# Twelve query projection jobs moved into the attention units of an eight-core transformer layer

### Which function is being tuned?

```python
q = _rms_norm(x @ Wq.T)          # per head of 128, [16, 8192, 128]
k = _rms_norm(x @ Wk.T)          # 4 heads
v = x @ Wv.T
attn = softmax(q @ k.T / sqrt(128))
y = attn @ v
vn = v / max(norm(v), 1e-12)
y = y - sum(y * vn, -1) * vn     # take out the part along v
out = y @ Wo.T
# x is the layer norm of the input; jnp casts and reshapes left out
```

### Which lines change?

The query stage keeps 20 jobs: both halves of heads 0 to 3, and the first half of the others. The second halves of heads 4 to 15 are cut into 24 pieces of 256 tokens, and each piece is done inside one attention unit: its 16 matmuls, of 256 columns, in steps 5 to 15, go into the first half of the values bank that is not in use (`yps[(u+1)%2]`); VectorE copies the result out in step 15, GpSimd squares it, a matmul with ones in step 3 of the next unit sums the squares into the second half of that unit's old bank, VectorE adds epsilon in step 4, ScalarE makes the root by a logarithm and an exponential after the exponential of step 8, GpSimd multiplies, and the piece is stored. To keep the bank free, the end of unit u-1 is scheduled anew: the dots go from step 7 to 18, the row sums from 12 to 20, a new copy takes the row sums out of PSUM in step 20, and the two reciprocals and the division go to steps 1, 8 and 12 of the unit after. Queries are loaded by unit rather than by head, the weights of the pieces and the output weights at other times, and the work on the value norms starts two jobs earlier.

```diff
-NQJ = 2 * NH
+NQJ = NH + 4
 NJ = NKJ + NQJ
 NU = 2 * NH
...
-QJ = [(0, 0), (1, 0), (2, 0), (0, 1), (1, 1), (2, 1)] + [(h, s) for h in range(3, 16) for s in range(2)]
+QJ = [(h, s) for s in range(2) for h in range(4)] + [(h, 0) for h in range(4, NH)]
+
+HJ = [(h, p) for h in (14, 15) + tuple(range(4, 14)) for p in range(2)]
+HU = list(range(8)) + list(range(9, 25))
+HG = {g: 2 if g % 2 and g < 15 else 1 for g in range(5, 16)}
...
-    rec = at("rec", [128, 512], F32, MBE)
     corr = at("corr", [128, 512], F32, MBE + 2048)
-    qth = [at("qth0", [128, TPC], BF16, SVB), at("qth1", [128, TPC], BF16, VTMP)]
-    accs = [at(f"accs{i}", [128, 1536], F16, ACCB + 3072 * i) for i in range(2)]
-    P_sb = [at(f"P{i}", [128, 1536], BF16, PB + 3072 * i if i < 5 else ACCB + 6144) for i in range(NP)]
-    yT = [at(f"yT{k}", [128, 4 * TPC], BF16, o) for k, o in enumerate([WK, WK + 8192, WK + 16384, YT3])]
+    qth = [at(f"qth{i}", [128, 512], BF16, SVB + 1024 * i) for i in range(4)]
+    accs = [at(f"accs{i}", [128, 1536], F16, X20 + 3072 * i) for i in range(2)]
+    P_sb = [at(f"P{i}", [128, 1536], BF16, PB + 3072 * i if i < 5 else QST) for i in range(NP)]
+    yT = [at(f"yT{k}", [128, 4 * TPC], BF16, o) for k, o in enumerate([WK, WK + 8192, VR + 24576, YT3])]
     wo_sb = [at(f"wo{h}", [128, D], BF16, o + 4096 * (h % 4))
-             for h, o in zip(range(NH), [KTR] * 4 + [VR] * 4 + [KTR + 16384] * 4 + [VR + 16384] * 4)]
+             for h, o in zip(range(NH), [KTR] * 4 + [VR] * 4 + [KTR + 16384] * 4 + [VR + 16384] * 2 + [XS - 8192] * 2)]
+
+
+    wqb = [at(f"wqb{i}", [128, D], BF16, KTR + 4096 * i) for i in range(2)]
+    qraw = at("qraw", [128, 256], F32, X20 + 6144)
+    qsq = at("qsq", [128, 256], BF16, XS + 16384)
+    qms = at("qms", [128, 256], F32, MBE + 4096)
+    qhb = [at(f"qhb{i}", [128, 256], BF16, KSQ + 1024 + 512 * i) for i in range(2)]
+    rsm = at("rsm", [128, 512], F32, MBE)
...
-        def head(h):
-            for part in range(2):
+        def load_q(u):
+            h, part = divmod(u, 2)
+            if (h, part) in QJ:
                 q = QJ.index((h, part))
                 s.wait_ge(q_st[q % 2], 16 * (q // 2 + 1))
-            s.dma_start(out=qth[h % 2][:, :], in_=qtd[h, :, :]).then_inc(qth_in[h % 2], 16)
+            else:
+                k = HJ.index((h, 1))
+                for i in (k - 1, k):
+                    s.wait_ge(hq_st[i % 2], 16 * (i // 2 + 1))
+            s.dma_start(out=qth[u % 4][:, :], in_=qtd[h, :, part * 512:(part + 1) * 512]).then_inc(qth_in[u % 4], 16)
+
+        def store_q(k):
+            h, p = HJ[k]
+            s.wait_ge(hh_done, k + 1)
+            s.dma_start(out=qtd[h, :, 512 + p * 256:768 + p * 256], in_=qhb[k % 2][:, :]).then_inc(hq_st[k % 2], 16)
 
         for q in range(NQJ):
-            h, half = QJ[q]
-            if q == 26:
+            h, part = QJ[q]
+            s.wait_ge(kh_done, NKJ + q + 1)
+            s.dma_start(out=qtd[h, :, part * 512:(part + 1) * 512], in_=qst[q % 2][:, :]).then_inc(q_st[q % 2], 16)
+            if q == 17:
                 s.wait_ge(ve_done, 4 * NBLK)
                 s.wait_ge(vred_done, NMY)
-                head(0)
-                head(1)
-            s.wait_ge(kh_done, NKJ + q + 1)
-            s.dma_start(out=qtd[h, :, half * 512:(half + 1) * 512], in_=qst[q % 2][:, :]).then_inc(q_st[q % 2], 16)
-        for h in range(2, NH):
-            s.wait_ge(s_done, 2 * (h - 1) * NG)
-            head(h)
+                for u in range(4):
+                    load_q(u)
+        for u in range(1, NU):
+            if u - 1 in HU:
+                store_q(HU.index(u - 1))
+            if 4 <= u + 2 < NU:
+                s.wait_ge(s_done, (u - 1) * NG)
+                load_q(u + 2)
 
...
-        for h in range(NH):
-            g.wait_ge(pv_done, (8 + h) * NG)
-            g.dma_start(out=wo_sb[h][:, :], in_=woT[tokens(h), :]).then_inc(wo_in[h], 16)
-        g.wait_ge(pv_done, 25 * NG)
-        g.dma_start(out=rup_sb[:, :], in_=rup).then_inc(rup_in, 16)
-        g.wait_ge(pv_done, 26 * NG)
-        g.dma_start(out=vbg_sb[:, :], in_=vbg).then_inc(vbg_in, 16)
+        def hidden_square(k):
+            g.wait_ge(hr_done, k + 1)
+            if k >= 1:
+                g.wait_ge(hss_done, k)
+            g.tensor_tensor(qsq[:, :], qraw[:, :], qraw[:, :], ALU.mult).then_inc(hs_done, 1)
+
+        def hidden_hat(k):
+            g.wait_ge(hp_done, k + 1)
+            if k >= 2:
+                g.wait_ge(hq_st[k % 2], 16 * (k // 2))
+            g.tensor_tensor(qhb[k % 2][:, :], qraw[:, :], qms[:, :], ALU.mult).then_inc(hh_done, 1)
+
+        def hidden_weights(h):
+
+            if h < 6:
+                g.wait_ge(hj_done, HJ.index((h + 10, 1)) + 1)
+                dst, signal = wq_sb[h - 2], wq_in[h - 2]
+            else:
+                if h >= 8:
+                    g.wait_ge(hj_done, HJ.index((h - 2, 1)) + 1)
+                dst, signal = wqb[h % 2], hw_in[h % 2]
+            g.dma_start(out=dst[:, :], in_=wq_h[h]).then_inc(signal, 16)
+
+        def out_weights(h):
+            if h >= 14:
+                g.wait_ge(hj_done, len(HJ))
+            g.dma_start(out=wo_sb[h][:, :], in_=woT[tokens(h), :]).then_inc(wo_in[h // 4], 16)
+
+        wo_at = {u: h for u, h in zip([9, 10, 11, 12, 13, 14, 16, 17, 18, 19, 20, 21, 25, 26, 27, 28],
+                                      list(range(2, 14)) + [0, 1, 14, 15])}
+        hw_at = {2: [4], 4: [5], 8: [6, 7], 11: [8], 13: [9], 15: [10], 17: [11], 19: [12], 21: [13]}
+        for u in range(NU):
+            if u >= 1:
+                if u - 1 in HU:
+                    hidden_hat(HU.index(u - 1))
+                g.wait_ge(pv_done, u * NG)
+            for h in hw_at[u] if u in hw_at else []:
+                hidden_weights(h)
+            if u in wo_at:
+                out_weights(wo_at[u])
+            if u == 29:
+                g.dma_start(out=rup_sb[:, :], in_=rup).then_inc(rup_in, 16)
+            if u == 30:
+                g.dma_start(out=vbg_sb[:, :], in_=vbg).then_inc(vbg_in, 16)
+            if u in HU:
+                hidden_square(HU.index(u))
...
         def subtract(u):
             v.wait_ge(corr_done, u + 1)
-            v.tensor_tensor(ysb[u % 2][:, :], ysb[u % 2][:, :], corr[:, :], ALU.subtract).then_inc(dve_seq, dv.up())
+            v.tensor_tensor(ysb[u % 2][:, :], ysb[u % 2][:, :], corr[:, :], ALU.subtract).then_inc(sub_done, 1)
+
+        def take_sums(u):
+            v.wait_ge(rsum_done, u + 1)
+            v.tensor_copy(rsm[:, :], yps[u % 2][:, :]).then_inc(rsm_done, 1)
 
         def invert(u, part):
-            v.wait_ge(rsum_done, u + 1)
-            v.reciprocal(rec[:, part * 256:(part + 1) * 256], yps[u % 2][:, part * 256:(part + 1) * 256]).then_inc(rec_done, 1)
+            r = rsm[:, part * 256:(part + 1) * 256]
+            v.wait_ge(rsm_done, u + 1)
+            v.reciprocal(r, r).then_inc(rec_done, 1)
 
         def divide(u):
             h, qb = divmod(u, 2)
             v.wait_ge(rec_done, 2 * u + 2)
-            v.wait_ge(dve_seq, dv.n)
+            v.wait_ge(sub_done, u + 1)
             v.tensor_tensor(yT[h // 4][:, (h % 4) * TPC + qb * 512:(h % 4) * TPC + (qb + 1) * 512],
-                            ysb[u % 2][:, :], rec[:, :], ALU.mult).then_inc(yT_done, 1)
+                            ysb[u % 2][:, :], rsm[:, :], ALU.mult).then_inc(yT_done, 1)
+
+        def hidden_out(k):
+            u = HU[k]
+            v.wait_ge(hj_done, k + 1)
+            if k >= 1:
+                v.wait_ge(hh_done, k)
+            v.tensor_copy(qraw[:, :], yps[(u + 1) % 2][:, 0:256]).then_inc(hr_done, 1)
+
+        def hidden_mean(k):
+            u, p = HU[k], HJ[k][1]
+            v.wait_ge(hss_done, k + 1)
+            v.scalar_tensor_tensor(qms[:, :], yps[u % 2][:, 256:512], 1.0 / HD,
+                                   mbe[1][:, 512 + p * 256:768 + p * 256], ALU.mult, ALU.add).then_inc(hm_done, 1)
 
         for n in range(NTOT):
             u, g = divmod(n, NG)
@@ -739,24 +826,36 @@
                     take_y(u - 1)
                 if g == 3:
                     product(u - 1)
-                if 4 <= g <= 5:
-                    join(u - 1, g - 4)
-                if g == 9:
+                if g == 4 and u - 1 in HU:
+                    hidden_mean(HU.index(u - 1))
+                if 5 <= g <= 6:
+                    join(u - 1, g - 5)
+            if g == 15 and u in HU:
+                hidden_out(HU.index(u))
+            if u >= 1:
+                if g == 17:
                     correct(u - 1)
-                if g == 11:
+                if g == 18:
                     subtract(u - 1)
-                if g == 16:
-                    invert(u - 1, 0)
-                if g == 18:
-                    invert(u - 1, 1)
                 if g == 20:
-                    divide(u - 1)
+                    take_sums(u - 1)
+            if u >= 2:
+                if g == 1:
+                    invert(u - 2, 0)
+                if g == 8:
```

(129 more changed lines are left out.)

### Where does the old version spend its time?

How to read it: one execution, slowest core, us unless ns; L and a number is a source line. 1 busy time by engine, 2 the same in 40 slices (tenths; PEclk the granted TensorE clock), 3 DMA queues, 4 the chain that set the end, 5 groups by cost and what they waited for, 6 DMA issues and landing times.

```text
span 2695.5 us, 38148 instructions; the slowest of 8 cores (2689.6 to 2695.5 us)
## 1 busy us (share of the span) xinstructions
PE 2628.2 (98%) x12298; PEld 1136.6 (42%) x12298; DVE 1437.5 (53%) x2073; ACT 1446.2 (54%) x1513; POOL 126.5 (5%) x243
## 2 busy tenths in 40 slices
PE   7999999999999999999999999999999999999998
PEld 3444444443333333333333345444444444444443
DVE  4677777655888888888888876510000000000013
ACT  4666666457999999999999964400000000000012
POOL 1000000000000000000000000000000000010000
PEclk9999999999999999999999999999999999999999
DMA  8334444440000111111100014543334343565435
GB/s 141 63 63 73 78 70 79 70 97 30 5 5 5 26 27 20 21 28 21 20 18 17 1 50 142 134 78 69 73 64 77 63 79 63 94 124 91 77 61 203
DMA packets 46702, 169.88 MB, mean 63 GB/s; under 512 B 5464, under 2 KB 9560, under 8 KB 42400
## 3 DMA queue, kind: packets, MB, share of 16 engines
q0 software_dynamic: 34272, 125.47, 27.1%
q1 hardware_dynamic: 12240, 41.99, 4.4%
HBM read 271.92 MB, written 20.97 MB: 109 GB/s over the span
## 4 chain that ended last, share of the span: by engine, by line
PE 85%; DVE 4%; DMA 4%; ACT 4%; issue 3%; DVEq 0%; ACTq 0%; POOL 0%; POOLq 0%; SPq 0%
PE S L1215 17%; PE yps L1230 15%; PE ops L1383 11%; PE gup L1347 11%; PE gup L1333 11%; PE accp L1160 5%; PE accp L1134 4%; PE accp L1185 4%; PE wop L1268 3%; DMA xt<-xT 3%; ACT P L1003 2%; PE ssp L1100 1%; DMA wk<-wk_h 1%; PE t2p L1359 1%; PE gup L1351 1%
## 5 line engine op out<-in xcount | busy, mean ns | idle before, releaser
L1003 ACT ACTIVATE P<-S 128x1536 bf16<-128x1536 f32 (+1 forms) x704 | 929.6, 1438 | 19.6 <-PE S L1215 9.4
L694 DVE TENSOR_TENSOR accs<-accs,P 128x1536 f16<-128x1536 f16 (+1 forms) x640 | 590.8, 923 | 123.9 <-ACT P L1003 115.3
L1215 PE MATMUL S<-qth,KT_sb 128*128 128x512 bf16 x2048 | 556.2, 378 | 16.0 <-ACT P L1003 5.3
L1230 PE MATMUL yps<-P,V_sb 128*128 128x512 bf16 x2048 | 557.1, 379 | 0.2
L827 DVE TENSOR_TENSOR hid<-sg,gup 128x512 bf16<-128x512 bf16 x86 | 58.9, 687 | 571.2 <-PE gup L1351 571.2
L1050 ACT ACTIVATE sg<-gup 128x512 bf16<-128x512 f32 x86 | 51.3, 597 | 581.1 <-PE gup L1340 581.1
L1347 PE MATMUL gup<-xn2T,wu 128*128 128x512 bf16 x1376 | 312.4, 380 | 0.0
L1333 PE MATMUL gup<-xn2T,wg 128*128 128x512 bf16 x1376 | 311.0, 379 | 1.3 <-DVE hid L827 1.3
L1383 PE MATMUL ops<-wdc,hid 128*128 128x512 bf16 x1376 | 302.4, 379 | 0.0
L1215 PEld LDWEIGHTS S<-qth,KT_sb 128*128 128x128 bf16 x2048 | 160.1, 96 | 336.9 <-issue 237.2
L1230 PEld LDWEIGHTS yps<-P,V_sb 128*128 128x128 bf16 x2048 | 199.0, 97 | 241.9 <-issue 2.7
(11 more groups left out here) (178 smaller groups left out, 1867.4 us busy)
## 6 DMA issues: line engine op xcount, KB each, us to landing
xt<-xT POOLq DMA_DIRECT2D x62, 512.0 KB, 5.8
wg<-wg_r POOLq DMA_DIRECT2D x43, 512.0 KB, 5.3
wu<-wu_r POOLq DMA_DIRECT2D x43, 512.0 KB, 7.2
wdc<-wd_r POOLq DMA_DIRECT2D x40, 512.0 KB, 5.0
wq<-wq_h POOLq DMA_DIRECT2D x16, 512.0 KB, 6.2
wo<-woT POOLq DMA_DIRECT2D x16, 512.0 KB, 5.7
xr<-x_my SPq DMA_DIRECT2D x8, 1024.0 KB, 7.0
x2d<-x SPq DMA_DIRECT2D x8, 1024.0 KB, 4.8
```

The source lines that it names most:

```text
L694: v.tensor_tensor(a[:, 0:w], a[:, 0:w], P_sb[n % NP][:, 0:w], ALU.add).then_inc(add_done, 1)
L1003: a.activation(P_sb[n % NP][:, 0:w], S_ps[n % 2][:, 0:w], AF.Exp, scale=SCALE, bias=SHIFT).then_inc(e_done, 1)
L1215: mm = te.matmul(S_ps[n % 2][:, j * 512:(j + 1) * 512], KT_sb[:, kvh * NT + kt * 128:kvh * NT + (kt + 1) * 128], qth[h % 2][:, qb * 512:(q ...
L1230: mm = te.matmul(yps[u % 2][:, :], V_sb[:, kvh * NT + kt * 128:kvh * NT + (kt + 1) * 128], P_sb[n % NP][:, j * 512:(j + 1) * 512], start=( ...
```

### How long did it take before?

| | us |
|---|---|
| time, median of 3 | 2700.15 (2699.6 to 2703.26) |
| the profiled execution: its own time | 2697.05 |
| its span, slowest core | 2695.5 |
| spans of the 8 cores | 2689.6 to 2695.5, granted clock 0.997 to 0.998 |
| TensorE busy | 2628.2 (98%) |
| ScalarE busy | 1446.2 (54%) |
| VectorE busy | 1437.5 (53%) |
| query projection, first to last matmul (L1185) | 514.9 to about 636 |
| attention exponentials (L1003), first and last start | 640.7 and 1590.0 |

### Did it help?

The kernel now needs 6.1% more time.

The changed kernel takes 2864.59 us (2863.9 to 2867.97), against 2701.7 us for the kernel before measured beside it: a ratio of 1.0608, 95% interval 1.0587 to 1.0629. That is slower by 163 us. The forecast of slower held, but 2864.59 us lies above the range of 2750 to 2840. Times are medians over all executions of a kernel, but ratios and profiles leave out the executions in which a die ran longer at a lower clock, and for the two kernels that only add a wait the time given is that of the one execution that remains.

A forecast was written before the change was run, and what follows sets the result against it. The prediction took ScalarE as attention's limit, by little over TensorE, and TensorE alone as the query stage's. 2700 - 44 + 29 + 82 + 40 + 4 = 2811 us, taken as 2803, range 2750 to 2840.

The forecast's parts named there:

- the first wait: TensorE's sum of squares, behind group 3's scores, waits for VectorE's copy of y: ScalarE loses about 3.4 us, 82 over 24 units.
- the second: TensorE's first piece waits for VectorE's mean, issued behind group 4's addition: about 1.8 us more, 40 us over 22 units.
- the 2.3 us that TensorE runs ahead: Kernel before: group 3's scores have been issued at 1298.25, the copy of y ends at 1300.54, 2.3 us later.
- the whole reciprocal of 1.75 us: On VectorE, a reciprocal of 1.75 us now stands ahead of the copy of y that TensorE waits for.
- the 3.7 of the forecast: TensorE stands for 3.7 us at the sum of squares; with one score buffer in hand ScalarE loses about 3.4.
- the 1.8: Extra time per unit, about 1.8 us, for the first piece's wait on VectorE's mean, two groups after the sum.
- a sum of 2811: The forecast's total in us: 2700 - 44 + 29 + 82 + 40 + 4 = 2811.
- 44 us leave the query stage: Query stage, TensorE alone: twelve of 32 jobs at 3.78 us leave, minus 44 us after rounding for transposes that stay.
- 29 us return as half-width matmuls: Attention: 24 pieces of 16 half-width matmuls, 1.7 us each, plus a sum; about 0.5 absorbed, 1.2 a unit left.
- the roots mostly hidden: Pieces' logarithm and exponential on ScalarE fall where TensorE is then the slower engine, and mostly hide; no size given.
- a longer VectorE tail: The longer VectorE tail was forecast to add about 4 us.
- a little less: Forecast taken below the 2811 sum, at 2803 us, since small gaps that exist now will be swallowed.

### Why the direction was right and the size was not

**The main cause.** TensorE works its list in order, and the change placed two instructions in it one step behind the VectorE work that they wait for: the sum of squares in step 3 behind the copy of y of step 2, and the first piece in step 5 behind the mean of step 4. TensorE issues the scores of a step well before VectorE has taken in the probabilities of the step before (in the kernel before, it was 2.3 us ahead of the end of the copy of y), so one step of distance is less than none. The trace shows 80.3 us of pauses at the sum and 36.5 us at the pieces, and behind most of the long ones the granted clock is 0.50 for some us. With the same work and the same sizes, but five steps between copy and sum and three between mean and first piece, the kernel took 2698.94 us instead of 2864.59. Those 166 us are the waits and what they bring.

**The pauses: right in mechanism, close in size.** The forecast gave 82 us to the first wait (24 units at 3.4) and 40 us to the second (22 at 1.8). TensorE's pauses in the trace are 80.3 and 36.5. The closeness is partly luck: the 2.3 us that TensorE runs ahead and the whole reciprocal of 1.75 us make 4.05, not the 3.7 of the forecast, and how 4.05 became 3.7 and then 3.4, and where the 1.8 comes from, is not worked out. In the runs the reciprocal's first half added 1.1 us to the pause (3.35 with it, 2.27 with it moved away), while the kernel before with nothing but the first wait added had 31 pauses of 2.39 us and took 112 us longer. So the wait needs no other part of the change to cost time.

**TensorE's clock: the step that failed.** The sum of the forecast priced a pause at the time in which ScalarE goes without scores and had no term for TensorE's clock behind it, as if the matmuls that catch up ran at full speed. In the changed kernel TensorE was idle 3.39 us, and from 1010.98 to 1014.00 us, busy throughout, it ran at a granted clock of 0.50, the lower of its two levels, 1.2 instead of 2.4 GHz; three matmuls took 1.49 us where they take 0.81. The slowest core's mean clock of 0.979 over 2862.7 us means about 120 us at half clock (2862.7 x 0.021 x 2, as time at half clock lowers the mean by half its share), against about 16 us before (2695.5 x 0.003 x 2); at half clock the work takes twice as long, so half of the 104 us between them, 52 us, is an estimate of what was lost. TensorE's busy time points to the same size: for the same 12502 matmuls it was 2672.7 us here and 2620.0 with the waits set apart, 52.7 us less. This is the largest part of the miss, 2864.59 against a sum of 2811. In the kernel before with one wait added, units with the same pause took 32.19 us at a whole clock and 33.63 and 33.85 us at a mean clock of 0.95: 1.4 to 1.7 us for one fall. The half-width matmuls are not what brings the clock down: with all of them in place and the waits apart, the cores' mean clock was 0.997 or 0.998, and in the kernel before, without any of them but with pauses of 3.73 us, it was 0.972 or 0.973 and the time 2876.05 us. The Trainium skill, page "TensorE: Matmul & The Clock Gate", section "What's actually happening", names these two levels and says that the clock rests low and that activity raises it; the traces agree on both levels, 0.50 and 1.00.

**The work that came back: too small.** The forecast had 44 us leave the query stage, and 43.9 left. It had 29 us return as half-width matmuls, 1.2 us in each of 24 units, with the roots mostly hidden. With the waits set apart, attention took 39.8 us more. Against a unit with neither (29.80 us), the pieces cost about 1.1 us, near the forecast. Sum and root cost 0.24 and 0.46 us where they stood alone, and 0.42 on top of the pieces, so they were not hidden: a unit with both took 31.33 us, of which TensorE was busy 30.70 and ScalarE 30.16. So even the well-placed version gains nothing: the kernel traded 44 us of TensorE for 40 us in a stage where neither TensorE nor ScalarE had slack (busy 937.0 and 930.3 of 951 us before).

**The small terms.** The 4 us for a longer VectorE tail did not come: from the start of the last exponential the kernel before takes 1105.5 us and the changed one 1104.1. Taking "a little less" than the sum, for gaps that would be swallowed, went the wrong way.

**The sum with measured terms.** The 39.8 us for the work hold 9.8 us of short waits that are left with the waits set apart, so of the 117 us of pauses 107 come on top. Then -43.9 for the query stage, +39.8 for the work, +107 for the pauses, +53 for the clock and -1.4 for the tail make about +154, against 163 measured (167 between the spans of the two traces). Of the rest, TensorE's waits for exponentials show about 10 us: 14.8 us in the changed kernel, 4.2 with the waits set apart. Beside the forecast's terms, the clock adds 53 us and the work 11, while the pauses are 15 below the 122 forecast and the tail 5 below its 4. Moving half of the reciprocal away, which cut the pauses from 117 to 98 us and the mean clock's loss from 0.021 to 0.016, brought the time to 2837.4 us: 19 us of pauses and about 14 us of clock against 27 measured. So these terms are right to some 10 us; no run had the pauses without the fall of the clock.

### What carries over to other kernels?

Before putting an instruction into an engine that works in order, take its place in time from the trace, not from the step number: compare when this engine reaches the slot with when the partner ends its work for it, and leave as many steps as that difference needs, with room for whatever else was put ahead of the partner. A pause of TensorE inside a dense stretch is to be priced with the clock that may fall behind it: here most of the pauses of 2.1 to 3.7 us were followed by a fall, at 1.2 to 1.7 us each. And work is hidden only where the busy engines have slack: in a stage where both were 98% busy, most of the columns moved into it came back as time (about 1.1 of 1.7 us a unit).

### What did the hardware show that was not expected?

A pause of 2.4 us is enough to halve TensorE's clock, but not always: in the kernel before with one wait added, the pauses of core 1 are alike (2.39 us in the mean), and the clock fell behind 23 of 31. One of three neighbouring units kept a clock of 1.00 and two had a mean of 0.95. With pauses of 3.73 us two neighbouring units had mean clocks of 0.95 and 0.91, and took 34.85 and 36.07 us, 1.2 us apart: the same pause can be followed by a longer stretch at half clock. In the changed kernel one unit took 37.66 us at a mean clock of 0.95 and another 40.16 at 0.92, as these windows of core 5 show (us, busy us of PE, PEld, DVE, ACT, POOL, the granted clock, the share of DMA and GB/s):

```profile
1005.48:1043.14 37.66, 32.49 (x148) 14.25 (x147) 27.12 (x33) 30.45 (x25) 3.12 (x4) 0.95 0.18 34
1119.00:1159.16 40.16, 34.06 (x148) 14.80 (x147) 27.11 (x33) 30.38 (x25) 2.58 (x3) 0.92 0.10 19
```

In the longer one the clock fell twice, behind the pause at the sum and again behind the pause of 2.13 us at the first piece, after which three matmuls take 1.49 us once more:

```profile
1130.29 0.53 PE L1373 MATMUL yps<-xt,wqb 128*128 128x256 bf16 x2 [2.13 <-DVE qms L818]
1130.61 1.49 PE L1343 MATMUL yps<-P,V_sb 128*128 128x512 bf16 x3
```
